# A recommendation kernel whose table rounding goes through two or three PSUM banks at once, with one-hots made a table ahead

## The diff under test

- `t_bank` and `g_bank` become slices of two larger PSUM tensors, so that one instruction can write or read two or three neighbouring banks. A table's rounded part goes to PSUM in one copy of up to 1280 columns (all of `t_bank`), or 1024 columns (both of `g_bank`, or the last two of `t_bank`), and VectorE subtracts it in one instruction. Table 8 stays in two halves; the last two blocks of tables 6 and the tenth are subtracted straight from SBUF. Which split must be done before a bank is written again is listed in `FREED_BY`.
- VectorE makes the one-hot of table k+2 behind the split of table k; before, it made the one-hot of table k ahead of the split of k (for k from 3 on).
- The first tile's transposes use only one bank (before: two), and come one lookup earlier, behind lookups 3 to 7 and no longer 4 to 8.
- ScalarE issues the loads of the first ids and of table 0; SyncE issued them before.
- The matmuls ahead of the first lookup go from 16 to 10.

```diff
-WARM_UP = 16
+WARM_UP = 10
 def groups_after(s, i):
-    late = groups(s) - lookups(s)
-    return range(max(i + late, 0) if i else 0, max(i + late + 1, 0))
+    late = groups(s) - lookups(s) + (s == 0)
+    return range(max(i + late, 0) if i else 0, min(max(i + late + 1, 0), groups(s)))
...
-        t_bank = [ctx.enter_context(nc.psum_tensor(f"t_bank{i}", [128, GRP, TILE], f32)) for i in range(TBANKS)]
-        g_bank = [ctx.enter_context(nc.psum_tensor(f"g_bank{i}", [128, 512], f32)) for i in range(2)]
+        t_banks = ctx.enter_context(nc.psum_tensor("t_banks", [128, TBANKS, 512], f32))
+        g_banks = ctx.enter_context(nc.psum_tensor("g_banks", [128, 2, 512], f32))
+        t_bank = [t_banks[:, i, :].rearrange("p (f c) -> p f c", c=TILE) for i in range(TBANKS)]
+        g_bank = [g_banks[:, i, :] for i in range(2)]
...
-        STAGED_KT = 512 // D
-        part_at = [(k, begin) for k in range(NTABLES) for begin in range(0, KTS[k], STAGED_KT)]
+        all_t = t_banks[:, :, :].rearrange("p b c -> p (b c)")
+        last_t = t_banks[:, 1:TBANKS, :].rearrange("p b c -> p (b c)")
+        all_g = g_banks[:, :, :].rearrange("p b c -> p (b c)")
+        PARTS = [(0, 0, 10, all_t), (1, 0, 8, all_g), (2, 0, 8, all_g), (3, 0, 10, all_t), (4, 0, 8, all_g),
+                 (5, 0, 8, last_t), (6, 0, 8, all_g), (6, 8, 10, None), (7, 0, 8, last_t),
+                 (8, 0, 4, g_bank[0]), (8, 4, 8, g_bank[1]), (K1H, 0, 8, all_g), (K1H, 8, 10, None)]
+
+        FREED_BY = {2: 1, 3: 0, 4: 2, 5: 3, 6: 4, 7: 5, 8: 6}
...
         def transpose_banks(s, u):
-            return TBANKS - 1 if s == 0 and u == 0 else TBANKS
+            return 1 if s == 0 and u == 0 else TBANKS
...
             sp.dma_start(index[:, 0:1, :], ids_gather[:, 0:1, :]).then_inc(index_loaded[0], 16)
-            load_ids(0)
             load_ids(1)
...
-            for k in range(K1H):
+            for k in range(1, K1H):
                 load_table(k)
...
             for k in range(ONEHOT_SLOTS):
                 make_onehot(k)
-            for k in range(K1H):
-                if k >= ONEHOT_SLOTS:
-                    make_onehot(k)
+            split_table(0)
+            for k in range(1, K1H):
                 split_table(k)
+                if k + 2 < K1H:
+                    make_onehot(k + 2)
...
+                if k == K1H:
+                    act.wait_ge(gram_copied[0], 2 * GBANKS)
+                elif k in FREED_BY:
+                    act.wait_ge(table_split, parts_split(FREED_BY[k]))
                 for n, begin, end in parts_of(k):
-                    if n >= STAGED:
-                        break
-                    if k == K1H:
-                        act.wait_ge(gram_copied[0], 2 * GBANKS)
-                    elif staged_before(n) is not None:
-                        act.wait_ge(table_split, staged_before(n) + 1)
-                    act.activation(staged_hi(n, end - begin), table_hi[k][0:KROWS, begin:end, :].bitcast(f32),
-                                   ACT.Copy).then_inc(hi_staged, 1)
+                    if PARTS[n][3] is not None:
+                        act.activation(staged_hi(n), table_hi[k][0:KROWS, begin:end, :].bitcast(f32),
+                                       ACT.Copy).then_inc(hi_staged, 1)
...
+            act.dma_start(ids[:, 0:PAIR], ids_onehot[0:1, 0:PAIR].broadcast_to([128, PAIR])).then_inc(ids_loaded[0], 16)
+            act.dma_start(table_raw[0][:, :, :], tables[TABLE_FIELDS[0]].rearrange("(p t) d -> p t d", t=KTS[0])
+                          ).then_inc(table_loaded[0], 16)
...
-                if k >= K1H - NGRP:
-                    copy_transposes(0, 0, range(k - (K1H - NGRP), k - (K1H - NGRP) + 1))
+                copy_transposes(0, 0, groups_after(0, k))
```

More of the change, by code:

```diff
@@ L260, in build, with parts_staged, staged_hi @@
         y_bank = [t_bank[2][0:1, 0, :], x_bank[0][0:1, 0:TILE]]
-        STAGED_KT = 512 // D
-        part_at = [(k, begin) for k in range(NTABLES) for begin in range(0, KTS[k], STAGED_KT)]
+        all_t = t_banks[:, :, :].rearrange("p b c -> p (b c)")
[5 more added lines that the diff above has]
+        FREED_BY = {2: 1, 3: 0, 4: 2, 5: 3, 6: 4, 7: 5, 8: 6}
         def parts_of(k):
-            return [(n, begin, min(begin + STAGED_KT, KTS[k])) for n, (of, begin) in enumerate(part_at) if of == k]
+            return [(n, begin, end) for n, (of, begin, end, _) in enumerate(PARTS) if of == k]
         def parts_split(k):
             return parts_of(k)[-1][0] + 1
[L276 to L286, removed]
+        def parts_staged(n):
+            return sum(place is not None for _, _, _, place in PARTS[0:n + 1])
+        def staged_hi(n):
+            _, begin, end, place = PARTS[n]
+            return place[0:KROWS, 0:(end - begin) * D].rearrange("p (t d) -> p t d", d=D)
         def lookup_sums(s, i):
@@ L500, in split_table @@
                 for n, begin, end in parts_of(k):
-                    if n < STAGED:
-                        dve.wait_ge(hi_staged, n + 1)
-                        hi = staged_hi(n, end - begin)
+                    if PARTS[n][3] is not None:
+                        dve.wait_ge(hi_staged, parts_staged(n))
+                        hi = staged_hi(n)
                     else:
```

## The computation

```python
e = jnp.stack([tbl_0[ids[:, 0]], tbl_1[ids[:, 1]], ..., tbl_25[ids[:, 25]]], axis=1)
combined = jnp.concatenate([dense_output[:, None, :], e], axis=1)      # 2048 x 27 x 128
interactions = jnp.einsum('bfd,bgd->bfg', combined, combined)
iu, ju = jnp.triu_indices(27, k=1)
z = jnp.concatenate([dense_output, interactions[:, iu, ju]], axis=1)
h = jnp.concatenate([z, dense_output], axis=1)
h = jnp.maximum(h @ W_top1 + b_top1, 0.0)                              # 607 -> 512
h = jnp.maximum(h @ W_top2 + b_top2, 0.0)                              # 512 -> 256
y = h @ W_top3                                                         # 256 -> 1
```

## The kernel as it stood

| | |
|---|---|
| measured, median of 3 | 362.95 us (362.59 to 363.09) |
| the profiled execution's own time | 362.56 us |
| its span in the profile | 360.8 us |
| TensorE matmul busy | 344.9 us, 96% |
| VectorE busy | 248.1 us, 69% |
| ScalarE busy | 178.1 us, 49% |
| GpSimd busy | 256.0 us, 71% |
| granted TensorE clock | 1.0 in the whole span |

### One profiled run, no edit

One profiled execution on the slowest core, in us unless ns is written; L12 is line 12 of the kernel. 1 busy time (PEld: TensorE's weight loads), 2 busy tenths in 40 slices (PEclk: granted clock), 3 DMA queues, 4 the chain that ended last, 5 costly groups with the idle time before them and its releaser, 6 DMA issues.

```text
span 360.8 us, 8580 instructions
## 1 busy us (share of the span) xinstructions
PE 344.9 (96%) x3602; PEld 296.0 (82%) x3602; DVE 248.1 (69%) x256; ACT 178.1 (49%) x355; POOL 256.0 (71%) x278
## 2 busy tenths in 40 slices
PE   6967889999999999999999999999999999999997
PEld 5967788778888788777887888888887888898886
DVE  7899879995769674796757937496757949433120
ACT  1997647334543445333463354543463354554553
POOL 5777777777777777777777777777777777777320
PEclk9999999999999999999999999999999999999999
DMA  5992933432125321343113512144113412242210
GB/s 182 365 343 72 279 99 92 134 84 67 53 75 151 81 55 51 96 134 80 55 53 101 138 55 54 56 131 119 55 53 99 114 51 55 59 112 55 64 25 2
DMA packets 22096, 36.03 MB, mean 100 GB/s; under 512 B 6808, under 2 KB 15210, under 8 KB 22058
## 3 DMA queue, kind: packets, MB, share of 16 engines
q0 software_dynamic: 8704, 17.62, 18.0%
q1 hardware_dynamic: 13354, 17.86, 16.2%
HBM read 32.32 MB, written 0.01 MB: 90 GB/s over the span
## 4 chain that ended last, share of the span: by engine, by line
PE 83%; DVE 7%; issue 5%; DMA 3%; ACT 1%; SPq 1%; DVEq 0%
PE x_bank L723 18%; PE x_bank L728 16%; PE g_bank L771 15%; PE x_bank L802 10%; PE t_bank L743 7%; PE x_bank L817 7%; PE x_bank L790 4%; DMA table_raw<-tbl 3%; DVE onehot L518 3%; DVE table_lo L507 2%; DVE blocks L532 1%; PE t_bank L817 1%; PE g_bank L723 1%; PE g_bank L728 1%; PE x_bank L823 1%
## 5 line engine op out<-in xcount | busy, mean ns | idle before, releaser
L479 POOL DMA_INDIRECT rows<-tbl,index x268 | 253.3, 945 | 83.0 <-issue 79.2
L518 DVE TENSOR_TENSOR onehot<-ids,row_number 128x2048 fp32r<-128x2048 int16 (+3 forms) x85 | 179.5, 2170 | 14.3 <-PE x_bank L728 12.7
L723 PE MATMUL x_bank<-onehot,table_hi 128*128 128x512 f32 (+1 forms) x370 | 87.4, 364 | 6.8 <-DVE onehot L518 2.9
L646 ACT ACTIVATE features<-x_bank 128x512 f32<-128x512 f32 (+1 forms) x43 | 40.1, 932 | 87.0 <-PE x_bank L728 82.2
L728 PE MATMUL x_bank<-onehot,table_lo 128*128 128x512 f32 (+1 forms) x370 | 82.6, 351 | 0.0
L532 DVE COPY blocks<-g_bank 26x208 f32<-26x208 f32 x128 | 46.6, 364 | 50.3 <-PE g_bank L771 41.0
L723 PEld LDWEIGHTS x_bank<-onehot,table_hi 128*128 128x128 f32 x370 | 58.4, 189 | 21.9 <-issue 6.4
L728 PEld LDWEIGHTS x_bank<-onehot,table_lo 128*128 128x128 f32 x370 | 61.4, 189 | 9.8
L771 PEld LDWEIGHTS g_bank<-features 128*58 128x58 f32 x2048 | 57.7, 133 | 9.0 <-issue 4.3
L771 PE MATMUL g_bank<-features 128*58 128x52 f32 x2048 | 61.3, 217 | 2.4 <-ACT features L594 1.5
L606 ACT ACTIVATE blocks<-g_bank 26x208 f32<-26x208 f32 x128 | 43.3, 338 | 23.9 <-PE g_bank L771 21.3
(11 more groups left out here) (50 smaller groups left out, 128.5 us busy)
## 6 DMA issues: line engine op xcount, KB each, us to landing
ids<-ids_onehot SPq DMA_DIRECT2D x36, 128.0 KB, 3.2
rows<-tbl,index POOLq DMA_INDIRECT x268, 3.0
table_raw<-tbl SPq DMA_DIRECT2D x6, 512.0 KB, 12.4
table_raw<-tbl SPq DMA_DIRECT2D x4, 640.0 KB, 11.8
dense_feature<-dense_t SPq DMA_DIRECT2D x8, 128.0 KB, 2.8
dense<-dense_t SPq DMA_DIRECT2D x8, 128.0 KB, 2.5
w1z<-w_pairs SPq DMA_DIRECT2D x1, 768.0 KB, 5.0
z<-blocks SPq DMA_DIRECT2D x7, 78.0 KB
```

The lines of the kernel that those rows point to most:

```text
L479: pool.indirect_dma_start(out=rows[u][:, n, :], out_offset=None, in_=tables[GATHER_FIELDS[n]], in_offset=bass.IndirectOffsetOnAxis(ap=inde ...
L518: dve.tensor_tensor(onehot[c % ONEHOT_SLOTS][0:KROWS, 0:blocks_made * width].rearrange("p (t c) -> p t c", c=width), ids[0:KROWS, col:end_ ...
L646: act.activation(slots[:, at:at + SHIFT * len(pairs) - SHIFT + 1:SHIFT, :], lookup_sums(s, i).rearrange("d (h c) -> d h c", c=PAIR), ACT.C ...
L723: pe.matmul(sums, table_hi[k][0:KROWS, kt, :], onehot_block(c, kt), start=kt == 0, stop=False)
```

## A guess before measuring

VectorE was taken to bound the first 39 us and GpSimd's gathers the end: 0.4, 1.0 and 0.7 us sum to 2.1 at the start, but only 0.1 to 0.6 reach the end. Predicted 362.55 us, 361.6 to 363.2.

## Timing with the edit

Slower: a run takes 0.61% more time than it did.

The changed kernel takes 364.68 us (median of 6 runs, 364.18 to 367.04) against 362.88 us before (6 runs, 362.28 to 363.09). The ratio is 1.0061, 95% interval 1.0037 to 1.0086; it is worked out over all executions, and the quotient of the two medians is 1.0050. So the change makes the kernel slower by 0.5 to 0.6%. The profiled execution of the changed kernel is its longest one (367.04 us, span 365.2 us); the others span 362.4 to 363.4 us, so what its end shows is larger than what the median has.

What follows compares the result with a forecast made beforehand.

Steps and rivals of the forecast that it cites:

- TensorE reaches its first feature products 2 us earlier: First 39 us, VectorE the limit: earlier first one-hot, less waiting and merged subtractions together give 2.1 us, TensorE about 2 us.
- the end doesn't follow because GpSimd's gathers set it: At the end, TensorE's 2 us lead becomes a wait for the last tile's fourth group; gain only 0.1 to 0.6 us.
- the change touches neither the first index load nor the gathers' pace: GpSimd's train: 268 gathers stay at an even 1.25 us, the one before the last issued near 335.1 us.
- its strongest way to slower: At the start, ScalarE's early loads delay the first index load and shift every gather: 363.5 us; slower was given 0.10.
- The first one-hot: VectorE's start: loads issued by ScalarE let it begin about 0.4 us earlier, part of the 1.20 us wait.
- The one-hots a table ahead: VectorE's start: most of the 1.36 us wait for the copy of table 2 goes, say 1.0 us.
- The merges: VectorE's start: 1024-column subtractions at 1.2 us replace two of 512 at 1.28; some nine give 0.7 us.
- the slack of 0.1 to 0.6 us: Near the end: the fourth group's rows land at 337.6 to 338.1 us, TensorE transposes them near 338.2.

## Afterwards

### Why the prediction was wrong

The prediction was 362.55 us, no measurable change, from two claims: TensorE reaches its first feature products 2 us earlier, and the end doesn't follow because GpSimd's gathers set it. The kernel became slower, 364.68 us against 362.88 (medians).

**The main cause: the change delays the first index load, and with it every gather.** ScalarE now issues 64 KB of ids and a 640 KB table at 0.74 and 1.17 us, and the 8.5 KB of indices that SyncE issues at 0.74 us land after 4.4 us and not after 1.7. GpSimd's first gather starts at 5.5 us and not at 2.7, and since its 268 gathers follow each other at 1.25 us without any slack, the last starts at 339.6 us and not at 336.4. TensorE then waits 2.76 us for the last tile's fourth group of rows, and runs at half its clock behind that. These are the figures of one execution, the longest (367.04 us); by how much the gathers are late in the others is not known. The numbers that show the cause: with the kernel before and the gathers alone held back by 3.0 us, it took 365.23 us against 362.69. With the kernel before and only these two loads moved to ScalarE, it took 363.67 us, 1.0 us more. With the two loads back on SyncE and all else of the change in place, it took 363.13 us, 0.44 us above the kernel before. So the loads account for some 1.4 of the 1.8 us by the medians, and for 0.34 of the 0.61% by the ratios (1.0061 less 1.0027); the intervals of these two ratios overlap, so the share is rough.

**The step that failed** is the sentence that the change touches neither the first index load nor the gathers' pace. The pace it left alone. The index load it does not touch in the code, but its time to landing depended on what was under way beside it from the other engine's queue. With the table alone on ScalarE the index took 3.3 us, with ids and table 4.4, with both held back until it had landed 1.7. The Trainium skill says on the page "DMA: Bandwidth & Descriptors", in "Queues, rings and completion order", that the queues of SyncE and ScalarE are rings on the same 16 DMA engines, and that each engine takes turns between the queues it has work for, a packet at a time. By that rule a short load at the head of one queue still shares the engines with a long one on the other, and these three landing times agree. The prediction did name this as its strongest way to slower, but gave it a chance of 0.10 and 363.5 us, a shift of 1 us or so; the trace has 2.8 to 3.2 us.

**TensorE's 2 us lead at its first feature products did not come.** This step failed too, apart from the loads: with them back on SyncE the first feature products started at 41.40 us, against 41.04 before. Near the end, at the last tile's third group of transposes, TensorE was then 0.9 us ahead of before, for the most part because a wait at about 46 us, 0.92 us long in the kernel before, was not there. That lead turned into a wait for the fourth group, as the prediction had it; the wait was 2.23 us long in that execution, for the group's last gather took 4.3 us to land and the group came 1.5 us later than before. Term by term, for the start:
- The first one-hot was to start 0.4 us earlier. It started at 5.12 us, 0.8 us later, for the ids were held up like the indices. With the loads back it was 4.77 us, against 4.31 before, though that code is the same.
- The one-hots a table ahead were to take 1.0 us off VectorE's wait of 1.36 us. In the changed kernel the one-hot of table 3 waited 1.54 us for the first lookup, and 0.85 us with the loads back, so 0.5 us at best was gained. And the 1.36 us were not there in each execution: with the gathers alone held back, the unchanged start had 0.17 us. The first lookup's second half needs the whole first split now, so TensorE stood idle for 3.45 us ahead of it. Its granted clock from 14 to 18 us was 0.50, and the ten matmuls took 2.50 us for 1.36; by estimate the 1.1 us between these are most of VectorE's wait of 1.54. The Trainium skill's page "TensorE: Matmul & The Clock Gate", in "Part 1: The HAM clock gate", gives the idle array half its clock, 1.2 GHz; the row at 0.50 agrees.
- The merges were put at 0.7 us. A pair takes 1.21 us for 1.28, so the six pairs give 0.4 us, and the two tables done in one instead of three parts (1.48 for about 1.62) give 0.3. This term held.
- Nothing was set down for the way from the last split to the feature products. It took 2.0 us before and 3.1 us with the loads back (38.28 to 41.40), after TensorE had waited up to 1.18 us for ScalarE to empty the one bank that is left for transposes, with two lookups still to do. So the last split ended 0.7 us earlier than before, the way behind it was 1.1 us longer, and the feature products came 0.4 us later.

**What held.** The end does follow the train of gathers once that is more than about 0.5 us late: held back by 3.0 us, the train cost 2.5. That is within the slack of 0.1 to 0.6 us that the prediction gave the last tile's fourth group. A lead of TensorE doesn't help against a late train: with ScalarE's loads in the kernel before, TensorE was 0.6 us ahead at its first feature products (40.42 us), then waited for rows 1.96 us at 45.3 us and 1.21 us near the end, in an execution of 364.93 us.

**What was not seen** is that the other chain is as tight. With the loads of ScalarE held back until the indices had landed, the gathers ran as before, TensorE's first feature products came 4.6 us later, TensorE was 3.3 us late near the end without a wait for rows, and the kernel took 366.33 us. So a start that is worse on either side is paid for. That a start better on one side alone gains nothing is argued and not shown: no run had TensorE early at its first feature products and the gathers on time.

**Open.** With the loads back the kernel is still 0.27% slower than before (interval 0.05 to 0.50%), and 0.12% by the medians: four of its ten executions took over 364 us. That a gather near the end took 4.3 us there, beside the copies that fill `z`, suggested a collision of the two; without those copies the median stayed, 363.08 us, and only the runs over 364 us were missing. The collision is not shown. Nor was the share of the warm-up matmuls, the single transpose bank and the order of the one-hots in those 0.27% told apart.

### What to carry to other kernels

Where an engine works at an even pace through a fixed train of issues (here 268 gathers at 1.25 us, 334 of 361 us) and the end has little slack behind it, a late start of the train is a late end: find the load that releases the first issue and treat it as the most urgent one of the kernel. A big load moved to another engine's queue can hold up small loads that are under way on the first, as it did here; look at issue to landing of those, before and after. And when two chains end within a microsecond of each other, price a change by both: hold one back on purpose by a few microseconds, and the slack is measured in one run. See too whether the execution in the trace is a typical one; here it was the longest.

### What the runs showed of the hardware that was not expected

- A load of 8.5 KB, first in its queue, landed after 1.7 us with nothing yet on the other engine's queue, 3.3 us beside a 640 KB load issued there at the same moment, and 4.4 us with 64 KB of ids and then the table there.
- TensorE's granted clock can be at 0.50 well after a wait has ended: 3.45 us of idle time from about 10.3 us on, then 0.50 from 14 to 18 us although it was busy all the while, and 1.00 from 20 us on. Behind a wait of 2.76 us that ended at 341 us the following eight matmuls took 2.79 us for 1.89. The length of the wait alone does not tell whether the clock falls: with the loads back on SyncE, a wait of 2.01 us that ended at 13.4 us was followed by 0.58 and 0.57 from 14 to 18 us, and one of 2.23 us near the end by 1.00. Two stretches of that execution (length, busy us of TensorE and its weight loads, VectorE, ScalarE, GpSimd, then the granted clock, DMA share and GB/s):

```profile
14.00:16.00 2.00, 2.00 (x13) 2.00 (x12) 1.15 (x2) 1.97 (x3) 1.39 (x2) 0.58 1.03 372
...
340.00:342.00 2.00, 2.00 (x13) 1.71 (x11) 0.00 (x0) 0.72 (x1) 0.00 (x0) 1.00 0.11 20
```
